# A gated cross-attention and ternary FFN block on eight cores: second quantisation scaled by 1/127, weight sums added in PSUM, other orders of work

**Profile.** How to read it: one execution, slowest core, us unless ns; L and a number is a source line. 1 busy time by engine, 2 the same in 40 slices (tenths; PEclk the granted TensorE clock), 3 DMA queues, 4 the chain that set the end, 5 groups by cost and what they waited for, 6 DMA issues and landing times.

```text
span 86.0 us, 1205 instructions; the slowest of 8 cores (84.8 to 86.0 us)
## 1 busy us (share of the span) xinstructions
PE 63.2 (74%) x334; PEld 42.2 (49%) x334; DVE 68.8 (80%) x156; ACT 70.3 (82%) x115; POOL 47.1 (55%) x70
## 2 busy tenths in 40 slices
PE   0000245199879989989999998999776996997940
PEld 0000124197525456874545695845645884536820
DVE  1044899997996797799999989999999998789340
ACT  1682989999993999978992999997999999959500
POOL 4000259999996999999605004807999717000000
PEclk9999999999999988888889999999999999999998
DMA  0989999999999999999995000000000000000312
GB/s 10 304 101 263 371 313 316 347 351 354 343 332 324 324 358 351 358 316 358 354 293 225 0 0 0 0 0 0 0 8 0 0 0 0 0 4 0 122 58 72
DMA packets 3465, 14.89 MB, mean 173 GB/s; under 512 B 386, under 2 KB 1154, under 8 KB 1922
## 3 DMA queue, kind: packets, MB, share of 16 engines
q1 hardware_dynamic: 3312, 14.75, 52.4%
q10 hardware_dynamic: 146, 0.07, 0.3%
HBM read 14.29 MB, written 0.52 MB: 172 GB/s over the span
## 4 chain that ended last, share of the span: by engine, by line
PE 40%; POOL 19%; issue 12%; DVE 10%; DMA 7%; ACT 6%; SPq 1%; DVEq 0%; POOLq 0%
PE bank L1202 11%; PE bank L1258 8%; DMA ctx_sb<-own_dram 7%; POOL ctx_sb L368 5%; PE bank L1153 5%; PE bank L1124 4%; POOL ternary L352 4%; POOL ctx_sb L360 4%; POOL raw L407 3%; PE bank L1168 3%; PE bank L1174 2%; ACT raw L580 2%; POOL had_w L376 2%; ACT ternary L468 2%; PE bank L1160 2%
## 5 line engine op out<-in xcount | busy, mean ns | idle before, releaser
L463 ACT ACTIVATE ternary<-raw 128x2048 bf16<-128x2048 f32 (+1 forms) x11 | 18.4, 1673 | 0.0
L1202 PE MATMUL bank<-ternary,xqT 128*128 128x512 bf16 x64 | 16.4, 403 | 0.0
L387 POOL TENSOR_SCALAR ternary<-ternary 128x2048 bf16<-128x2048 int16 (+1 forms) x6 | 10.7, 1788 | 6.2 <-DVE ternary L789 3.8
L468 ACT ACTIVATE ternary<-raw,cols 128x2048 int16<-128x2048 f32 (+1 forms) x7 | 11.5, 1636 | 1.8 <-DVE cols L781 1.8
L382 POOL TENSOR_SCALAR ternary<-raw,cols 128x2048 int16<-128x2048 f32 (+1 forms) x6 | 10.6, 1774 | 0.7 <-DVE cols L781 0.7
L1160 PE MATMUL bank<-had_w,hi 128*128 128x256 f32 (+1 forms) x32 | 9.6, 328 | 1.7 <-DVE lo L860 1.7
L1202 PEld LDWEIGHTS bank<-ternary,xqT 128*128 128x128 bf16 x64 | 6.3, 103 | 6.8 <-issue 3.7
L1161 PE MATMUL bank<-had_w,lo 128*128 128x256 f32 (+1 forms) x32 | 9.0, 309 | 0.0
L1153 PE MATMUL bank<-ctx_sb,stage 128*128 128x512 f32 x16 | 7.9, 616 | 0.8 <-POOL ctx_sb L368 0.8
L1105 PE MATMUL bank<-ident,cam 128*128 128x128 f32 x2 | 0.9, 462 | 10.2 <-DVE cam L696 10.2
L1160 PEld LDWEIGHTS bank<-had_w,hi 128*128 128x128 f32 x32 | 6.0, 189 | 3.4 <-DVE lo L860 3.0
(11 more groups left out here) (122 smaller groups left out, 157.2 us busy)
## 6 DMA issues: line engine op xcount, KB each, us to landing
raw<-w_gate_dram SPq DMA_DIRECT2D x4, 1024.0 KB, 14.0
raw<-w_up_dram SPq DMA_DIRECT2D x4, 1024.0 KB, 23.7
raw<-w_down_dram SPq DMA_DIRECT2D x4, 1024.0 KB, 31.7
ctx_sb<-own_dram SPq DMA_DIRECT2D x4, 256.0 KB, 6.6
x_sb<-own_dram SPq DMA_DIRECT2D x2, 256.0 KB, 3.4
out_dram<-x_sb SPq DMA_DIRECT2D x4, 128.0 KB, 2.5
ident<-identity_dram ACTq DMA_DIRECT2D x1, 64.0 KB, 3.4
had<-hadamard_dram SPq DMA_DIRECT2D x1, 64.0 KB, 7.2
```

The lines of the kernel that those rows point to most:

```text
L387: pool.tensor_scalar(piece(ternary, m, i), piece(quotient, m, i), 1.0, -1.0, ALU.min, ALU.max).then_inc(ternary_done[m][i], 1)
L463: act.activation(share(ternary, m, i), share(raw, m, i), ACT.Abs, accum_out=wpart[:, SHARES * m + i:SHARES * m + i + 1]).then_inc(summed[" ...
L468: act.activation(piece(quotient, m, i), piece(raw, m, i), ACT.Copy, scale=winv[:, m:m + 1]).then_inc(rounded["scalar"][m], 1)
L1202: last = pe.matmul(dst[:, :], xqT[:, k, P * t:P * (t + 1)], ternary[:, m, at:at + D], start=(k == 0), stop=(k == KB - 1))
```

**Starting point.**

| | before |
|---|---|
| median of 3 runs | 87.73 us (87.25 to 91.35) |
| profiled execution, time | 87.77 us |
| its span on the slowest core | 86.0 us |
| PE (TensorE matmul) busy | 63.2 us, 74% |
| DVE (VectorE) busy | 68.8 us, 80% |
| ACT (ScalarE) busy | 70.3 us, 82% |
| POOL (GpSimd) busy | 47.1 us, 55% |
| granted TensorE clock, 33 to 40 us | 0.81 |
| chain that ended last | PE 40%, POOL 19%, issue 12%, DVE 10%, DMA 7%, ACT 6% |

**Computes.**

```python
def act_quant(x):
    scale = 127.0 / jnp.clip(jnp.max(jnp.abs(x), axis=-1, keepdims=True), 1e-5)
    return jnp.clip(jnp.round(x * scale), -128.0, 127.0) / scale

def weight_quant(w):
    scale = jnp.clip(jnp.mean(jnp.abs(w)), 1e-5)
    return jnp.clip(jnp.round(w / scale), -1.0, 1.0) * scale

def h_bitlinear(x, w):
    return act_quant(fwht(x)) @ weight_quant(w).T

def ffn(h, w_gate, w_up, w_down):           # weights 2048x512, 2048x512, 512x2048
    return h_bitlinear(silu(h_bitlinear(h, w_gate)) * h_bitlinear(h, w_up), w_down)

# x: 4x512x512, ctx: 4x512x512
x = x + tanh(g_xattn) * einsum('emk,enk->emn', act_quant_fp8(layernorm(x)), weight_quant_fp8(ctx))
x = x + tanh(g_ffn) * ffn(layernorm(x), w_gate, w_up, w_down)
```

**Change tried.** The second quantisation: the factor 1/127 goes into the magnitudes (ScalarE's `scale` for tile 1, one operation for tile 0). The guard of 1e-5, divided by the step and by 127 ahead of time (`least2`), is the initial value of the maximum. The reciprocal of the maximum is then the scale itself; the step is multiplied in at the end (`final_scale`). The weight sums: the five partial sums of a matrix are added by five accumulating one-column products in PSUM, instead of one five-column product and a reduction on VectorE. Some steps go to other engines, and most lists have another order. The order of the context, x, and weight steps on ScalarE, and some orders in the middle of VectorE's and TensorE's lists, are left out below; there ScalarE makes the high parts of both tiles (`high_h2`) one behind the other, and it makes the sums (0, 4) and (2, 3) which VectorE made.

```diff
-CTX_RESTORED_BY = ("act", "pool", "pool", "pool")
-OUTPUT_BY = ("pool", "pool")
+CTX_RESTORED_BY = ("pool", "dve", "pool", "dve")
+OUTPUT_BY = ("dve", "pool")
 LAST_BIT_BY = ("dve", "dve", "pool", "pool")
-Y_KEPT_BY = ("dve", "act", "act", "act")
-CROSSED_BY = ("pool", "dve", "dve")
+Y_KEPT_BY = ("dve", "dve", "act", "dve")
+CROSSED_BY = ("pool", "dve", "pool")
 Z_ROUNDED_BY = ("act", "act", "act", "act", "act", "act", "act", "act")
-Z_TURNED_KEPT_BY = ("act", "act", "act", "act", "dve", "act", "act", "act")
-
-
-SUMMED_BY = (("vector", "scalar", "scalar", "scalar", "vector"),
+Z_TURNED_KEPT_BY = ("act", "act", "act", "dve", "act", "act", "act", "act")
+
+
+SUMMED_BY = (("vector", "scalar", "scalar", "scalar", "scalar"),
              ("scalar", "scalar", "scalar", "vector", "scalar"),
-             ("scalar", "scalar", "scalar", "vector", "scalar"))
+             ("scalar", "scalar", "scalar", "scalar", "scalar"))
-              ("gpsimd", "scalar", "scalar", "scalar"))
+              ("gpsimd", "scalar", "gpsimd", "scalar"))
...
-        tiny_gates, tiny_w = tiny[:, 0:2], tiny[:, 2:2 + NM * SHARES]
+        tiny_gates, tiny_w = tiny[:, 0:2], tiny[:, 2:2 + NM]
...
             first_rsqrt(0)
-            ctx_scaled(1)
             x_diagonal(0)
             first_rsqrt(1)
             signed(0, 5)
+            ctx_scaled(1)
             ctx_scaled(3)
-            ctx_dequantised(1)
+            ctx_dequantised(0)
             x_diagonal(1)
             ctx_dequantised(2)
-            ctx_dequantised(3)
             signed(5, 10)
             w_round(0, 1)
-            first_output(0)
             second_rsqrt(0)
             w_round(0, 2)
+            w_round(0, 3)
             second_rsqrt(1)
-            w_round(0, 3)
             w_clamp(0, 3)
             w_clamp(0, 2)
             w_round(1, 0)
             w_round(1, 1)
-            w_clamp(1, 7)
             cross(1)
             last_bit(0, 1)
             last_bit(0, 3)
+            w_round(2, 0)
+            w_round(2, 2)
             w_clamp(2, 1)
-            w_round(2, 0)
+            cross(5)
             first_output(1)
-            w_clamp(2, 2)
-            w_clamp(2, 3)
...
-                act.activation(mag[:, own], part[:, T - 1, own], ACT.Abs).then_inc(mag_done, n)
+                act.activation(mag[:, own], part[:, T - 1, own], ACT.Abs, scale=1.0 / 127.0).then_inc(mag_done, n)
...
+            w_abs(2, 3)
             w_abs(2, 2)
-            keep_y(2)
-            w_abs(2, 0)
+            identity_narrowed()
             silu(5)
+            high_part(4)
             silu(6)
-            high_part(4)
             w_round(2, 1)
             high_part(5)
             silu(7)
-            keep_y(4)
-            w_round(2, 2)
             high_part(6)
             round_z(3)
+            keep_y(4)
+            round_z(0)
+            high_part(7)
+            w_round(2, 3)
+            round_z(1)
             round_z(2)
-            round_z(1)
-            high_part(7)
-            keep_zqT(3)
-            w_round(2, 3)
-            keep_y(6)
             magnitude(0, 2)
-            identity_narrowed()
-            round_z(0)
             magnitude(2, 1)
-            keep_zqT(2)
+            keep_zqT(0)
             magnitude(3, 1)
             keep_zqT(1)
-            keep_zqT(0)
+            keep_zqT(2)
             round_z(4)
             round_z(6)
+            keep_zqT(4)
             round_z(5)
             keep_zqT(6)
...
-            def w_sum(m):
-
+            def w_scale(m):
+
+                one = slice(m, m + 1)
                 dve.wait_ge(wspread_done, m + 1)
-                dve.tensor_reduce(wsum[:, m:m + 1], tiny_w[:, SHARES * m:SHARES * (m + 1)], AX_X, ALU.add).then_inc(wsum_done, 1)
-
-            def w_mean(m):
-
-                one = slice(m, m + 1)
-                dve.wait_ge(wsum_done, m + 1)
-                dve.tensor_scalar(wscale[:, one], wsum[:, one], 1.0 / (FF * D), 1e-5, ALU.mult, ALU.max).then_inc(wscale_done, 1)
+                dve.tensor_scalar(wscale[:, one], tiny_w[:, one], 1.0 / (FF * D), 1e-5, ALU.mult, ALU.max).then_inc(wscale_done, 1)
                 dve.wait_ge(wscale_done, m + 1)
                 dve.reciprocal(winv[:, one], wscale[:, one]).then_inc(winv_done, 1)
-
-            def w_scale(m):
-                w_sum(m)
-                w_mean(m)
...
             def maximum_half(half):
 
                 low, high = slice(512 * half, 512 * (half + 1)), slice(1024 + 512 * half, 1536 + 512 * half)
                 dve.wait_ge(mag_done, GROUPS - 1 + half)
                 if half:
+                    dve.wait_ge(am2_done, 3)
+                else:
+                    dve.wait_ge(least2_done, 1)
                     dve.wait_ge(am2_done, 2)
-                dve.tensor_tensor_reduce(mag[:, low], mag[:, low], mag[:, high], 1.0, am2_low if half else 0.0, ALU.add, ALU.max,
+                dve.tensor_tensor_reduce(mag[:, low], mag[:, low], mag[:, high], 1.0, am2_low if half else least2[:, 1:2], ALU.add, ALU.max,
                                          accum_out=am2[:, 1:2] if half else am2_low).then_inc(am2_done, 1)
 
             def second_scale(t):
 
                 one = slice(t, t + 1)
-                dve.wait_ge(zs_done, 2)
-                dve.wait_ge(am2_done, (1, 3)[t])
-                dve.tensor_scalar(tm2[:, one], am2[:, one], zs[:, one], 1e-5, ALU.mult, ALU.max).then_inc(tm2_done, 1)
-                dve.wait_ge(tm2_done, t + 1)
-                dve.reciprocal(rec2[:, one], tm2[:, one]).then_inc(rec2_done, 1)
-                dve.wait_ge(rec2_done, t + 1)
-                dve.tensor_scalar(sq2[:, one], rec2[:, one], zs127[:, one], None, ALU.mult).then_inc(sq2_done, 1)
+                if t < T - 1:
+                    dve.wait_ge(least2_done, 1)
+                    dve.wait_ge(am2_done, 1)
+                    dve.tensor_scalar(am2[:, one], am2_low, 1.0 / 127.0, least2[:, one], ALU.mult, ALU.max).then_inc(am2_done, 1)
+                dve.wait_ge(am2_done, (2, 4)[t])
+                dve.reciprocal(sq2[:, one], am2[:, one]).then_inc(sq2_done, 1)
...
-                dve.tensor_scalar(zs127, zs, 127.0, None, ALU.mult).then_inc(zs_done, 1)
+                dve.reciprocal(zsrec, zs).then_inc(zsrec_done, 1)
+                dve.wait_ge(zsrec_done, 1)
+                dve.tensor_scalar(least2, zsrec, 1e-5 / 127.0, None, ALU.mult).then_inc(least2_done, 1)
...
-                    dve.tensor_scalar(kd, wscale[:, 2:3], tg[:, 1:2], 1.0 / 127.0, ALU.mult, ALU.mult).then_inc(kud_done, 1)
+                    dve.tensor_scalar(kd, wscale[:, 2:3], tg[:, 1:2], None, ALU.mult).then_inc(kud_done, 1)
                     dve.wait_ge(kud_done, 2)
-                dve.tensor_scalar(s2f[:, one], tm2[:, one], kd, None, ALU.mult).then_inc(s2_done, 1)
+                dve.tensor_scalar(s2f[:, one], am2[:, one], zs[:, one], kd, ALU.mult, ALU.mult).then_inc(s2_done, 1)
...
             x_step(0)
             ctx_least(0)
+            first_variance(1)
             ctx_maximum(2)
+            x_maximum(1)
             ctx_scale(0)
+            x_step(1)
             ctx_maximum(3)
-            x_maximum(1)
+            x_up(0)
             ctx_least(1)
+            x_codes(0)
+            ctx_scale(1)
             ctx_up(0)
-            ctx_scale(1)
-            first_variance(1)
             ctx_codes(0)
-            x_up(0)
             ctx_up(1)
-            x_codes(0)
-            x_step(1)
             ctx_codes(1)
             ctx_up(2)
+            ctx_dequantised(1)
+            ctx_up(3)
+            x_up(1)
             ctx_codes(2)
-            x_up(1)
-            ctx_up(3)
             x_codes(1)
             ctx_codes(3)
+            ctx_dequantised(3)
             w_abs(0, 0)
-            w_abs(0, 4)
             w_scale(0)
-            gate_constant()
             first_sum(0)
             second_statistics(0)
+            first_output(0)
             w_clamp(0, 0)
             first_sum(1)
             second_statistics(1)
             low_h2(0)
+            low_h2(1)
             w_clamp(0, 1)
-            low_h2(1)
+            gate_constant()
...
             second_maximum(0)
-            low_part(5)
             second_scale(0)
             final_scale(0)
+            low_part(5)
+            low_part(6)
             times_up(7)
-            low_part(6)
             pair(5, 0)
             pair(5, 1)
+            w_clamp(2, 2)
             low_part(7)
-            cross(5)
             w_clamp(2, 0)
+            keep_zqT(3)
+            keep_y(6)
+            w_clamp(2, 3)
             pair(7, 0)
             pair(7, 1)
             last_bit(1, 0)
             maximum_half(1)
             second_scale(1)
             last_bit(1, 2)
+            last_bit(1, 1)
             z_codes(4)
-            last_bit(1, 1)
             z_codes(6)
-            keep_zqT(4)
-            last_bit(1, 3)
-            z_codes(5)
             final_half(0, 0)
             final_half(0, 1)
             final_scale(1)
```

(101 more changed lines are left out.)

**Outcome.** Change in run time: +2.5%.

The changed kernel took 89.44 us (median of four executions, 89.13 to 89.75). The kernel before took 87.06, 87.25, 87.73 and 91.35 us in the same rounds: the median of all four is 87.49 us, that of the first three 87.25 us. The ratio is 1.025 to the latter, with a 95% interval of 1.021 to 1.029: slower, and outside the predicted range of 84.9 to 88.4 us.

What follows compares the result with a forecast made beforehand. No single bound: VectorE, ScalarE and TensorE each busy 74 to 82%, the chain of waits moving between them. 0.5 - 1.5 + 1.0 + 0.45 + 0.8, about 1.2 us gained, took 87.7 to 86.5 us, range 84.9 to 88.4.

Steps and rivals of the forecast that it cites:

- Weight sums: The three weight sums on TensorE: five accumulating two-pass products replace one, 0.8 us more each, minus 0.2 us: 1.5 us lost.
- strongest way to the other side: All three weight sums fully on TensorE's path (2.0 to 2.5 us), GpSimd's savings cancelled, only the tail's 0.45 us left: 89.5 us.
- Front: Up to 25 us: one restore fewer on GpSimd, two more on VectorE, which loses half a weight sum: 0.5 us gained.
- Late middle: A 2.0 us weight rounding moves from ScalarE to GpSimd, two clamps to VectorE, a crossing off VectorE: 1.0 us gained.
- Tail, the scale: In the tail, one of three scale operations, each 0.2 us long, remains for tile 1: 0.45 us gained.
- Tail, the down products: ScalarE rounds group 0 before the magnitudes, so TensorE, which had waited 0.81 us, begins the last products earlier: 0.8 us gained.

**Why the prediction was wrong.**

The main cause of the slowdown is the new form of the weight sums. Put alone into the kernel before, it took 89.28 us beside 87.14, a ratio of 1.024, as much as the whole change with 1.025. Taken out of the changed kernel, it left a ratio of 1.0115, so it is the largest single part there (1.46 us by stages) but not the only one: new orders and placements at the tail lose 1.5 us more, and the gains of the rest are only 1.05 us.

The prediction was 86.5 us, a gain of 1.2 us; measured was a loss of about 2 us. The loss by the sums was in its sum, at about its true size. The step that failed is what was set against it: moving work between the engines and changing their orders was to gain 2.3 us (0.5 at the front, 1.0 in the late middle, 0.8 at the down products), and by the stages it lost 1.0 us (0.54 gained, 1.5 lost), with some 0.3 us more lost outside them.

The stages here are two lengths on cores at a granted clock of 0.99 or more: the first from the start of the first weight sum's product, at 26 us, to the search for the greatest magnitude of tile 0, called the maximum, at 61 to 62 us; the second from there to the last sum of the output. They were 35.00 and 20.20 us in the kernel before, and 35.92 and 21.19 us in the changed one. Point by point:

- **Weight sums, right in size.** A loss of 1.5 us was counted for ten small passes of TensorE in place of two, three times. The ten passes took 1.01 us of the chain of waits each time. In the changed kernel the sums cost 1.46 us from the first sum to the maximum, all of it from the first two. What was missed is that in the kernel before the third one is on the path too: there they cost 2.1 us. The prediction's strongest way to the other side was all three sums in full with the other gains lost, at 89.5 us. That the time came out there, with 89.44 us, is in part luck: two sums were on the path, the gains were lost, and a loss in the tail was added that this way did not have.
- **Front, wrong.** A gain of 0.5 us was expected from one context restore fewer on GpSimd. No gain is seen: the first weight sum began at 26.01 to 26.14 us in the three kernels with the old front, and at 26.11 to 26.80 us in the five with the new one (medians of the cores at full clock, 26.17 us in the changed kernel; single cores spread from 25.5 to 26.8 and from 25.0 to 27.1 us). GpSimd had one tile fewer, but its two tiles took 3.31 and 2.26 us in the chain, where three took 1.39 + 3.29 us before. The first of them ran while VectorE wrote codes from two operands in SBUF, among them its own new restore. That VectorE held it up is read from this overlap and was not tried by itself.
- **Late middle, half the gain, and a loss behind it.** A gain of 1.0 us was expected there from a rounding off ScalarE. The other orders gained 0.54 us up to the maximum with the old sums in both kernels (35.00 to 34.46 us) and 1.19 us with the new (37.11 to 35.92). Which of the moves gained it was not tried. Behind the maximum they lost. With one step of VectorE of 0.7 us, the low part of group 5, put back ahead of the second scale, that stage shrank by 0.51 us (21.20 to 20.69): TensorE's next transform waits for it. Another 1.0 us of loss stays there: 20.69 us in the changed kernel with the low part first and the old sums, against 19.69 us in the kernel before with the new quantisation alone.
- **Tail, the scale: right.** Of three small operations one was to remain, worth 0.45 us. The new quantisation alone gained 0.51 us in that stage and took the time from 87.16 to 86.75 us, ratio 0.9946.
- **Tail, the down products: wrong.** 0.8 us was expected from rounding group 0 ahead of the magnitudes. TensorE did begin its down products sooner, 11.15 us behind the start of the maximum (73.97 - 62.82) instead of 11.39 (72.29 - 60.90, core 6 of both). But after the first four it waited 0.99 us, for ScalarE, which had waited 1.12 us for the crossing on GpSimd. The products of tile 0 left it 16.06 us behind the maximum (78.88) instead of 15.01 (75.91). The prediction had costed the crossing as work taken off VectorE and had not asked who waits for it. With the old sums and the low part first these waits remain, and the products of tile 0 ended 0.56 us later than with the new quantisation alone (15.57 against 15.01 us): so these waits explain about half of the 1.0 us that stays. Another 0.33 us arises right behind, before the first down product of tile 1. There TensorE waited 0.44 us for ScalarE to keep the turned codes of group 4, a step of 0.60 us; VectorE had done it in 0.42 us, with a wait of 0.17 us. That the crossing and this step are the causes is read from the waits. With the crossing back on VectorE, in exchange for a weight clamp, the stage took 1.8 us more, as the two ran into each other, so this does not tell.

By stage the parts are: sums +1.46, other orders before the maximum -0.54, quantisation -0.51, low part +0.51, other late orders +1.00, in all +1.92 us. That this equals the growth of the two stages, 0.92 + 0.99 = 1.91 us, is no check: each part is a difference of neighbouring kernels (that of the quantisation was measured on the kernel before), and the last one is what was left over. The times differ by 2.19 us (89.44 against 87.25), so some 0.3 us lies outside the two stages. With the old sums and the low part first it is more: the stages are then 0.09 us shorter than in the kernel before, and the time is 0.47 us longer (87.63 beside 87.16). By its profile that part lies ahead of the first weight sum, which began at 26.80 us instead of 26.01. The new front is the likely place; that is not shown, and which step of it would lose the time stays open.

**What to carry to other kernels.**

Count small products by their passes and weight loads, not by their columns. Merging a tiny reduction into a saturated TensorE was a bad trade: 0.15 us saved on VectorE cost 0.7 to 0.8 us of the end for each of the two sums on the path (1.46 us for both). When a step moves to an engine that seems free, ask for its length there beside what the other engine then runs, and for who waits for it. A chain of tiny dependent operations between a maximum and its use is worth shortening where the end waits for it: two fewer gave 0.5 us here.

**What the runs showed of the hardware.**

The size of the collisions between VectorE and GpSimd had not been expected, and they hit in both directions. In the changed kernel GpSimd's crossing of two groups took 2.83 us at 53.66 us, and 4.15 us at 69.54 us, where VectorE ran three clamps of the down weights, 0.7 us each; that the clamps lengthened it is read from the overlap. With that crossing moved to VectorE it took 3.11 us beside a GpSimd clamp of 1.89 us, and in the kernel before 1.42 us with GpSimd idle. The Trainium skill, page "SBUF — State Buffer", section "Who interferes with whom", says that a VectorE operation with two SBUF inputs contends with a GpSimd operation that reads SBUF, and that the port pair they share is an exclusive lock. The crossing on VectorE agrees in size, 1.69 us more beside a 1.89 us clamp.

The price of a pass did not fall from 128 columns to one. Ten one-column passes of a weight sum took 1.17 us and eight warm-up passes of 128 columns 1.05 us, 0.12 to 0.13 us each. The timeline of the weight loads of the changed kernel, core 6, has one load for each pass:

```profile
38.06 1.20 PEld L1123 LDWEIGHTS bank<-cols,ones 128*128 128x128 f32 x10
```

The Trainium skill, page "TensorE: Matmul & The Clock Gate", section "Back-to-back issue gap", says that in a stream of load and product pairs the spacing is set by both operations. The trace agrees: the load alone fills the 0.12 us.
